# Two-layer graph attention on one core: layer 1 changed from head pairs over 1024 rows to single heads over 2048 rows

## The chip, the cores and the metric

One NeuronCore of a Trainium2 chip runs the whole kernel. The metric is the device time of one launch in microseconds, lower is better. TensorE (PE), VectorE (DVE), ScalarE (ACT), GpSimd (POOL) and the DMA queue of SyncE (SP) each run a program of their own and meet at semaphores.

## The reference

8192 nodes with 128 features, a dense 0/1 adjacency matrix of 8192 x 8192, two attention layers. Layer 1 (8 heads of 16 features) is where the change lies:

```python
h = jnp.maximum(_layernorm(x, axis=-1), 0.0)
h = node_features @ W_w.T + W_b                      # 8192 x 128, as 8 heads of 16
scores = s_src[:, :, None] + s_dst[:, None, :] + a_b[0]
scores = jax.nn.leaky_relu(scores, negative_slope=0.2)
scores = jnp.where(adjacency_matrix[None, :, :] == 0, -1e9, scores)
attn = jax.nn.softmax(scores, axis=-1)
h_agg = jnp.einsum('hij,jhd->ihd', attn, h_heads)
x = x + elu(h_agg + node_features)
```

Layer 0 has the same form with 2 heads of 64 features and runs before it. exp(leaky_relu(s_i + s_j)) is a product of a factor of i and a factor of j on either side of the sign of s_i + s_j. So the softmax sums of a row are two matrix products with 0/1 weights: the adjacency, and the adjacency where s_i + s_j is negative.

## The kernel before

The program has five stages: a prologue for layer 0, the main loop of layer 0 (which also turns the int32 adjacency into transposed fp8 bytes, `adjT8` in HBM), a prologue for layer 1, the main loop of layer 1, and a final pass (`fin_*`) that adds the residual, applies the activation and stores the output. Only the two last change in more than the order of a few exponentials.

In layer 1 the 64 blocks of 128 neighbours j are taken in 16 groups of `GJ1` = 4. A **sweep** (`Sweep`) does two heads, w.h and w.h + 1. It goes over 8 chunks of `CW` = 1024 rows i, so the loop body `chunk` runs 4 x 8 = 32 times, with 16 groups in each. One group is this:

- ACT (`side1_act`, L965) writes for the first head four 0/1 blocks of 128 x 1024 by `Sign`, whose bias is s_j; in 6 of the 16 groups (`SHARED`) it also does one block of the second head.
- DVE (`masks1`) writes the other blocks of the second head by a compare (L1005), waits for the adjacency tile, and ANDs both heads' masks with it as 1024 int32 words each (L1017).
- PE (`group`, L1052) multiplies: for each of 4 blocks j and 8 row blocks i of 128, three matmuls with an fp8 weight tile of 128 x 128 and 102 moving columns: mask of head 0, mask of head 1, adjacency (for both heads). Each of the 8 PSUM banks holds the sums of one row block, 306 columns.
- SP (`main1_sync`, L1087) loads the adjacency for 8 blocks j, 1 MB, in runs of 4 KB, once in two groups, into one of 4 slots.

The masks have `SLOTS` = 4 slots; `masks_free` counts the groups that PE has finished, `mask_ready` the ANDs, `side_act` and `side_dve` the compares. At the end of a chunk ACT copies the 8 banks to SBUF (`copy_out1`, L977), and POOL (`main1_pool`, L1116 to L1135) adds the three bf16 parts, scales, repairs empty rows, divides (a `pow` with exponent -1, L1133) and stores 128 KB. The row scores s_i of a chunk are broadcast to all partitions by DMA (L955): two tiles in turn for ACT's head, one single tile `s1bcD` for DVE's head, which SP can load only when the previous chunk's compares are done.

The order of the work is written out by hand in the loops; no planner is in it. `at(c, per, k)` gives the semaphore value for step k of chunk c.

Of the kernel before, what the change touches and what calls it, by code (L numbers as in the profile page):

```python
# [22 lines left out]
P = 128  # L23
# [11 lines left out]
JP = 8  # L35
# [6 lines left out]
AHEAD = 2  # L42
DVE0 = ((3, 0), (3, 1))
SHARED = (3, 5, 7, 9, 11, 13)
WIDE = 2
# [4 lines left out]
def gat_kernel(nc, x, adj, W1, b1, W2, b2, W3, W3T, b3, a, Ww, WwT, Wb, aw, ab, ident_in, out):  # L50
# [6 lines left out]
    NP = NB // JP  # L57
    NP0 = NB // JP0
    NW = N // CW
    NG0 = NB // GJ0  # L60
    NG1 = NB // GJ1
    XW = max(H0 * 2 * PARTS * K0, H1 * 2 * PARTS * K1)

    ctx = ExitStack()
    with ctx:
# [114 lines left out]
        r = Region(0, SLOTS * 2 * WIDE * JP * CH // 4, work)  # L180
# [180 lines left out]
        def pro_pool(p):  # L361
# [114 lines left out]
        def pro_act(p):  # L476
# [34 lines left out]
            def exps(q):  # L511
# [3 lines left out]
                for e in range(2):  # L515
                    for t in range(2):
                        power = (t + (e + 1) * p.l) % 2
                        nc.scalar.activation(bexp[:, bl, e:H:2, t], dexp[:, bl, e:H:2], ACT.Exp,  # L518
                                             scale=SLOPE if power else 1.0).then_inc(p.s["b_exp"], 1)
# [404 lines left out]
        agg_step = sem("agg_step")  # L924
        agg_stored = sem("agg_stored")


        class Sweep:

            def __init__(self, w):  # L930
                self.w, self.h = w, 2 * w
                self.c0, self.c1 = w * NW, (w + 1) * NW

        sweeps = [Sweep(w) for w in range(H1 // 2)]

        def sweep_loops(eng, chunk):

            for n, w in enumerate(sweeps):
                with eng.Fori(w.c0, w.c1 - 1) as c:
                    chunk(w, c, (w, c + 1))  # L940
                chunk(w, w.c1 - 1, (sweeps[n + 1], w.c1) if n + 1 < len(sweeps) else None)

        def pair_loops(eng, chunk):

            for n, w in enumerate(sweeps):
                with eng.Fori(0, NW // 2 - 1) as pair:
                    c = pair * 2 + w.c0
                    chunk(w, c, 0, (w, c + 1))
                    chunk(w, c + 1, 1, (w, c + 2))
                chunk(w, w.c1 - 2, 0, (w, w.c1 - 1))  # L950
                chunk(w, w.c1 - 1, 1, (sweeps[n + 1], w.c1) if n + 1 < len(sweeps) else None)

        def s1_load(w, c, who, slot=0):
            eng, dst, done = ((act, s1bcA[slot], s1A_in), (sync, s1bcD, s1D_in))[who]
            eng.dma_start(dst, s1row1[c - w.c0, w.h + who].unsqueeze(0).to_broadcast([P, CW])).then_inc(done, 16)  # L955

        def side1_act(w, c, k, slot):

            wait_alone(act, masks_free, at(c, NG1, k + 1))
            if k == SHARED[0]:  # L960
                wait_alone(act, s1D_in, at(c, 16, 16))
            blocks = [(0, j) for j in range(GJ1)] + ([(1, GJ1 - 1)] if k in SHARED else [])
            for h, j in blocks:
                s1 = (s1bcA[slot], s1bcD)[h].rearrange("p (a n) -> p a n", a=WIDE)
                last = nc.scalar.activation(mask8[k % SLOTS][h][:, :, j // PAIR, :, j % PAIR].bitcast(i8), s1, ACT.Sign,  # L965
                                            bias=s2_all[:, k * GJ1 + j, w.h + h:w.h + h + 1])
            last.then_inc(side_act, 1)

        def copy_out1(w, c):

            wait_alone(act, stage_free, at(c, 1, 1))
            for b in range(IW):
                if b < IW - 1:
                    wait_alone(act, sums_ready, at(c, IW - 1, b + 1))
                else:
                    wait_alone(act, masks_free, at(c, NG1, NG1 + SLOTS))
                nc.scalar.copy(stage1[:, b, :], bank[b][:, 0:3 * M1]).then_inc(bank_free, 1)  # L977

        def main1_act():
            act.sem_inc(bank_free, IW)  # L980
            s1_load(sweeps[0], 0, 0)
            act.wait_ge(s1A_in, 16)
            for k in range(AHEAD):
                side1_act(sweeps[0], 0, k, 0)

            def chunk(w, c, slot, following):

                for k in range(AHEAD, NG1):
                    side1_act(w, c, k, slot)
                    if k == AHEAD and following:  # L990
                        wait_alone(act, side_act, at(c, NG1, AHEAD))
                        s1_load(*following, 0, 1 - slot)
                if following:
                    wait_alone(act, s1A_in, at(c, 16, 32))
                    for k in range(AHEAD):
                        side1_act(*following, k, 1 - slot)
                copy_out1(w, c)

            pair_loops(act, chunk)

        def masks1(w, c, k):

            wait_alone(dve, masks_free, at(c, NG1, k + 1))
            for j in range(GJ1 - (k in SHARED)):
                last = nc.vector.tensor_scalar(mask8[k % SLOTS][1][:, :, j // PAIR, :, j % PAIR],  # L1005
                                               s1bcD.rearrange("p (a n) -> p a n", a=WIDE),
                                               s2_all[:, k * GJ1 + j, w.h + 1:w.h + 2], 0.0, ALU.add, ALU.is_lt, saturate=False)
            last.then_inc(side_dve, 1)
            q, part = k // PER_GROUP, k % PER_GROUP
            if part == 0:  # L1010
                wait_alone(dve, adj_in[q % SLOTS], at(c, 16 * NP // SLOTS, 16 * (q // SLOTS + 1)))
            pairs = slice(part * GJ1 // PAIR, (part + 1) * GJ1 // PAIR)
            m0 = adj8[q % SLOTS][:, :, pairs, :, :].rearrange("p a j n t -> p a (j n t)").bitcast(i32)
            for n in range(2):
                wait_alone(dve, (side_act, side_dve)[n], at(c, NG1, k + 1))
                m = mask8[k % SLOTS][n].rearrange("p a j n t -> p a (j n t)").bitcast(i32)
                nc.vector.tensor_tensor(m, m, m0, ALU.bitwise_and).then_inc(mask_ready, 1)  # L1017

        def main1_dve():
            dve.wait_ge(s1D_in, 16)  # L1020
            for k in range(AHEAD):
                masks1(sweeps[0], 0, k)

            def chunk(w, c, slot, following):
                for k in range(AHEAD, NG1):
                    masks1(w, c, k)
                if following:
                    wait_alone(dve, s1D_in, at(c, 16, 32))
                    for k in range(AHEAD):
                        masks1(*following, k)  # L1030

            pair_loops(dve, chunk)

        def main1_pe():
            pe.sem_inc(masks_free, SLOTS)

            def group(w, c, k):
                wait_alone(pe, mask_ready, at(c, 2 * NG1, 2 * (k + 1)))
# [251 lines left out]
```

## Time and profile before

| | us |
|---|---|
| median of 3 runs | 4585.44 (4574.64 to 4587.04) |
| the profiled execution's own time | 4577.14 |
| its span, first to last instruction | 4575.4 |
| up to the start of layer 1's main loop | 1821 |
| layer 1's main loop, 1821 to 4524 | 2703 |
| final pass, from 4524 | 51.4 |

Times in the profile are us from the start of the span. Busy time of an engine is the time in which at least one of its instructions ran; the mean of one instruction is longer than its share of it where neighbours overlap. "Idle before" is the time that the engine stood still ahead of an instruction, with what ended it. PEclk is the granted TensorE clock as a share of 2.4 GHz.

### The profile page before, as it was taken

How to read it: one execution, taken by the hardware profiler on the slowest of the kernel's cores; microseconds unless marked ns; L12 is line 12 of the kernel's file. 1: busy time of each engine (PE TensorE's matmuls, PEld its weight loads, DVE VectorE, ACT ScalarE, POOL GpSimd, SP SyncE). 2: the span in 40 equal slices, each digit the busy share in tenths (PEclk: the TensorE clock that was granted, in tenths of full speed). 3: DMA queues.
4: the chain of work that ended last, by engine and by line, in shares of the span. 5: the costliest groups of instructions: out<-in, count | busy, mean ns of one | idle time of the engine just before them, and what ended most of it. 6: DMA issues, size and time to landing. Idle time of an engine off the chain costs nothing.

```text
span 4575.4 us, 155237 instructions
## 1 busy us (share of the span) xinstructions
PE 3936.2 (86%) x66018; PEld 3856.3 (84%) x66018; DVE 3817.9 (83%) x4351; ACT 3566.1 (78%) x4401; POOL 1496.9 (33%) x1535
## 2 busy tenths in 40 slices
PE   4499999999999972898889988998898988888985
PEld 3499999999999962898888888988888988888985
DVE  7566666566665667999999999999999999999998
ACT  4566666666666644998899998898998988898985
POOL 6233554345433546122313213213113122122132
PEclk8799999999999986999999999999999999998997
DMA  1789899989999841333333333333333333333334
GB/s 41 106 141 155 144 141 159 151 143 142 160 142 157 133 124 58 101 123 123 106 114 123 115 114 121 110 115 120 115 119 113 120 123 106 114 125 104 123 118 178
DMA packets 418792, 565.14 MB, mean 124 GB/s; under 512 B 282078, under 2 KB 291040, under 8 KB 409888
## 3 DMA queue, kind: packets, MB, share of 16 engines
q1 hardware_dynamic: 369112, 449.38, 34.1%
q0 software_dynamic: 38832, 79.44, 16.5%
q10 hardware_dynamic: 10146, 25.63, 1.6%
q8 instruction: 603, 9.88, 0.9%
q14 instruction: 99, 0.81, 0.1%
HBM read 604.38 MB, written 84.21 MB: 150 GB/s over the span
## 4 chain that ended last, share of the span: by engine, by line
PE 36%; DVE 31%; issue 12%; ACT 11%; DMA 5%; POOL 2%; SPq 2%; POOLq 1%; DVEq 1%; ACTq 0%
PE bank L793 26%; DVE work L1005 19%; ACT work L965 10%; DVE work L1017 8%; PE bank L1052 8%; DMA work<-s_rows 3%; SPq L809 1%; DMA work<-in_adj 1%; POOL work L391 1%; DVE work L446 1%; POOLq L206 1%; PE bank L582 1%; DVE Xt L450 1%; DMA work<-work 1%; DMA work<-agg_dram 0%
## 5 line engine op out<-in xcount | busy, mean ns | idle before, releaser
L1052 PE MATMUL bank<-Xt,work 128*128 128x102 bf16 x49152 | 2396.4, 212 | 342.1 <-DVE work L1017 251.9
L1052 PEld LDWEIGHTS bank<-Xt,work 128*128 128x128 fp8e4 x49152 | 2362.3, 99 | 376.4 <-issue 367.7
L965 ACT ACTIVATE work<-work,s_all 128x1024 int8<-128x1024 f32 x2240 | 2346.5, 1149 | 181.1 <-PE bank L1052 169.0
L793 PE MATMUL bank<-Xt,work 128*128 128x195 bf16 x16384 | 1438.4, 250 | 118.4 <-DVE work L749 72.7
L793 PEld LDWEIGHTS bank<-Xt,work 128*128 128x128 fp8e4 x16384 | 1425.4, 98 | 131.4 <-issue 123.8
L1005 DVE TENSOR_SCALAR work<-work,s_all 128x1024 fp8e4<-128x1024 f32 x1856 | 1437.6, 834 | 87.8 <-DMA work<-s_rows 82.3
L673 ACT ACTIVATE work<-work,s_all 128x512 int8<-128x512 f32 x1536 | 967.4, 713 | 424.7 <-PE bank L793 364.4
L1017 DVE TENSOR_TENSOR work<-work 128x1024 int32<-128x1024 int32 x1024 | 1239.3, 1249 | 9.8 <-ACT work L965 9.5
L744 DVE TENSOR_TENSOR work<-work 128x1024 int32<-128x1024 int32 x256 | 340.1, 1329 | 499.4 <-ACT work L673 258.3
L1116 POOL TENSOR_TENSOR work<-work 128x816 f32<-128x816 f32 x32 | 101.1, 3158 | 1978.3 <-ACT work L977 1978.3
L749 DVE TENSOR_TENSOR work<-work 128x1024 int32<-128x1024 int32 x256 | 328.0, 1281 | 0.1
L727 DVE TENSOR_SCALAR work<-work,s_all 128x512 fp8e4<-128x512 f32 x512 | 274.5, 578 | 55.7 <-PE bank L793 30.5
L866 POOL TENSOR_TENSOR work<-work,Ai 128x390 f32<-128x390 f32 x60 | 53.3, 889 | 502.5 <-ACT work L691 499.2
L662 POOL DMA_DIRECT2D work<-in_adj x128 | 95.0, 744 | 225.2 <-DMA work<-work 154.4
L977 ACT COPY work<-bank 128x306 f32<-128x306 f32 x256 | 84.4, 450 | 99.0 <-PE bank L1052 99.0
L391 POOL TENSOR_TENSOR work<-work 128x256 f32<-128x256 f32 x128 | 109.3, 873 | 62.0 <-ACT work L518 41.5
L1133 POOL TENSOR_TENSOR x_in<-work,minus 128x16 f32<-128x16 f32 x32 | 113.7, 3554 | 5.7 <-POOL work L1132 5.7
L691 ACT COPY work<-bank 128x390 f32<-128x390 f32 x64 | 26.4, 498 | 107.3 <-PE bank L793 107.3
L582 PE MATMUL bank<-wcat,work 128*128 128x132 f32 (+1 forms) x256 | 43.3, 344 | 66.5 <-DVE work L456 66.4
L582 PEld LDWEIGHTS bank<-wcat,work 128*128 128x128 f32 x256 | 41.9, 248 | 67.7 <-DVE work L456 67.7
L1118 POOL TENSOR_TENSOR work<-work 128x544 f32<-128x544 f32 x64 | 89.9, 1405 | 11.4 <-POOL work L1118 5.7
L1122 POOL TENSOR_TENSOR work<-work,Ai 128x136 f32<-128x136 f32 x64 | 75.4, 1197 | 7.7 <-POOL work L1122 7.7
(100 smaller groups left out, 1454.2 us busy)
## 6 DMA issues: line engine op xcount, KB each, us to landing
work<-adjT SPq DMA_DIRECT2D x256, 1024.0 KB, 5.1
work<-in_adj POOLq DMA_DIRECT2D x128, 512.0 KB, 13.3
adjT<-work SPq DMA_DIRECT2D x64, 1024.0 KB, 5.2
work<-s_rows ACTq DMA_DIRECT2D x48, 512.0 KB, 5.7
work<-s_rows SPq DMA_DIRECT2D x32, 512.0 KB, 4.2
work<-x_dram SPq DMA_DIRECT2D x16, 512.0 KB, 7.0
work<-in_x SPq DMA_DIRECT2D x8, 512.0 KB, 9.8
work<-work SPq DMA_TRANSPOSE x256, 4.9
```

Of the source, the lines that this page charges most:

```text
L391: pool.tensor_tensor(o[:, :, :, t, 0:HD], Vv.rearrange("p b (h d) -> p b h d", h=H), bc(bexp[:, bl, 0:H, t], HD), ALU.mult)
L582: last = nc.tensor.matmul(bank[t % 4][:, b * p.VW:(b + 1) * p.VW], hT[:, (2 * t + b) * P:(2 * t + b + 1) * P], wcat[p.l][:, 0:p.VW], start ...
L673: last = nc.scalar.activation(mminus[k % SLOTS][:, h, j // PAIR, :, j % PAIR].bitcast(i8), s1bc0[slot][:, h, :], ACT.Sign, bias=s2_all[:, ...
L727: last = nc.vector.tensor_scalar(mminus[k % SLOTS][:, h, j // PAIR, :, j % PAIR], s1bc0[slot][:, h, :], s2_all[:, k * GJ0 + j, h:h + 1], 0 ...
L744: nc.vector.tensor_tensor(m, m, adj_words0(k), ALU.bitwise_and).then_inc(minus_ready0, 1)
L749: nc.vector.tensor_tensor(words0(mplus[k % SLOTS]), words0(mminus[k % SLOTS]), adj_words0(k), ALU.bitwise_xor).then_inc(plus_ready0, 1)
L793: last = nc.tensor.matmul(bank[n][:, t * PARTS * K0:(t + 1) * PARTS * K0], m[k % SLOTS][:, h, j // PAIR, i * P:(i + 1) * P, j % PAIR], X0[ ...
L965: last = nc.scalar.activation(mask8[k % SLOTS][h][:, :, j // PAIR, :, j % PAIR].bitcast(i8), s1, ACT.Sign, bias=s2_all[:, k * GJ1 + j, w.h ...
L1005: last = nc.vector.tensor_scalar(mask8[k % SLOTS][1][:, :, j // PAIR, :, j % PAIR], s1bcD.rearrange("p (a n) -> p a n", a=WIDE), s2_all[:, ...
L1017: nc.vector.tensor_tensor(m, m, m0, ALU.bitwise_and).then_inc(mask_ready, 1)
L1052: last = nc.tensor.matmul(bank[i][:, n * M1:(n + 1) * M1], mask, X1[:, b, o:o + M1], start=b == 0 and n == 0, stop=b == NB - 1 and n == 2, ...
L1133: chain(pool.tensor_tensor(rec1, ep[:, :, :, HD1], minus1[:, 0:IW * 2].rearrange("p (i h) -> p i h", h=2), ALU.pow))
```

## The change

Layer 1 now takes 4 chunks of `CW` = 2048 rows, and in each chunk the 8 heads one after the other: again 32 sweeps of 16 groups of 4 blocks j.

- Per sweep (one head) 64 masks of 128 x 2048 are made, 27 by DVE (`compare1`) and 37 by ACT. `SHARED` is now (1, 4, 7, 10, 13), the groups in which ACT does three of four. DVE ANDs 2048 words once per group (`keep1`), after it has made the compares of the next group.
- PE does per group first the adjacency: 2 of the 16 row blocks, 4 blocks j, one matmul with 408 columns each, which sums for all 8 heads. Over 8 sweeps the 16 row blocks are covered. Then 4 x 16 mask matmuls of 102 columns. This makes 6 sums in 6 banks (`SUMS`); the banks of successive sweeps are taken in rotation from the 8, and all mask sums wait for `mask_ready`, the adjacency sums don't.
- DVE reads the six banks straight from PSUM by `reduce_sum` over the three parts (`take_sums`), two of them behind the AND of group 0 of the next sweep, four behind that of group 1. ACT's copies fall away.
- POOL scales and adds into `acc_num` and `acc_den` with 8 instructions per sweep. The repair and the division move to DVE, once per chunk (`normalise1`), and the store of a chunk is one of 1 MB, but for the last chunk, which the final pass reads from SBUF.
- SP loads 1 MB of adjacency per group, in runs of 2 KB, so 512 loads instead of 256, and all broadcasts of s_i (1 MB each, 32 of them, in two tiles in turn).
- In the prologues the exponentials of a quarter are 2 instructions instead of 4.

```diff
-SHARED = (3, 5, 7, 9, 11, 13)
-WIDE = 2
+SHARED = (1, 4, 7, 10, 13)
+WIDE = 4
...
+        def on_act(k):
+            return GJ1 // 2 + (k in SHARED)
...
+        def compare1(c, h, k):
+            if k == 0:
+                wait_alone(dve, s1_in[h % 2], at(c, 16 * H1 // 2, 16 * (h // 2 + 1)))
+            wait_alone(dve, masks_free, at(c, SPAN, h * NG1 + k + 1))
+            s1 = s1bc1[h % 2].rearrange("p (a n) -> p a n", a=WIDE)
+            for j in range(on_act(k), GJ1):
+                last = nc.vector.tensor_scalar(mask8[k % SLOTS][:, :, j // PAIR, :, j % PAIR], s1,
+                                               s2_all[:, k * GJ1 + j, h:h + 1], 0.0, ALU.add, ALU.is_lt, saturate=False)
+            last.then_inc(side_dve, 1)
...
+        def take_sums(c, h, banks):
+            if 0 in banks:
+                wait_alone(dve, stage_free, at(c, H1, h + 1))
+            for t in banks:
+                if t == 1:
+                    wait_alone(dve, adj_free, at(c, SPAN, (h + 1) * NG1 + SLOTS))
+                elif t == SUMS - 1:
+                    wait_alone(dve, masks_free, at(c, SPAN, (h + 1) * NG1 + SLOTS))
                 else:
+                    wait_alone(dve, sums_ready, at(c, H1 * (SUMS - 2), h * (SUMS - 2) + (1 if t == 0 else t)))
...
+                src = sum_bank(h, t)[:, 0:4 * M1].rearrange("p (s t k) -> p s k t", t=PARTS, k=K1)
+                nc.vector.reduce_sum(dst, src, axis=AX.X).then_inc(bank_free, 1)
...
+                        if k < NG1 - 1:
+                            compare1(c, h, k + 1)
...
+                        keep1(c, h, k)
+                        if k < 2 and h > 0:
+                            take_sums(c, h - 1, ((0, 1), range(2, SUMS))[k])
...
+                        for t in range(SUMS):
+                            if k == 0:
+                                wait_alone(pe, bank_free, at(c, H1 * SUMS, h * SUMS + t + 1))
+                            if t == PER_SWEEP:
+                                wait_alone(pe, mask_ready, at(c, SPAN, h * NG1 + k + 1))
...
+                                        adj8[k % SLOTS][:, i // IB, j // PAIR, i % IB * P:(i % IB + 1) * P, j % PAIR],
+                                        XA[:, b, :, 1, :], start=b == 0, stop=b == NB - 1, skip_group_check=True)
...
+                            wait_alone(sync, adj_free, at(c, SPAN, h * NG1 + k + 1))
+                            wait_alone(sync, mask_ready, at(c, SPAN, h * NG1 + k + 1 - SLOTS))
+                            adj_load(c, h, k)
...
+                pool.tensor_tensor(stageA, stageA, bc(Ai[:, pair, :], K1), ALU.mult)
+                pool.tensor_tensor(stageM[:, :, 0, :], stageM[:, :, 0, :], bc(Ci[:, rows, h], K1), ALU.mult)
+                chain(pool.tensor_tensor(stageM[:, :, 1, :], stageM[:, :, 1, :], bc(Ai[:, rows, h], K1), ALU.mult))
+                pool.tensor_tensor(acc_num[:, own, :, :], acc_num[:, own, :, :], stageA[:, :, :, 0:HD1], ALU.add)
+                pool.tensor_tensor(acc_den[:, own, :], acc_den[:, own, :], stageA[:, :, :, HD1], ALU.add)
+                chain(pool.tensor_tensor(stageM[:, :, 0, :], stageM[:, :, 0, :], stageM[:, :, 1, :], ALU.subtract))
+                pool.tensor_tensor(acc_num[:, :, h, :], acc_num[:, :, h, :], stageM[:, :, 0, 0:HD1], ALU.add)
+                chain(pool.tensor_tensor(acc_den[:, :, h], acc_den[:, :, h], stageM[:, :, 0, HD1], ALU.add))
...
             for t in range(NF + 1):
+                if t == 2:
+                    normalise1(NR - 1)
+                    dve.wait_ge(agg_ready, NR)
```

## Rows read from the trace of the kernel before

**Rows 1.** Busy time by stage: stretch, its length, each engine, PEclk, DMA share, GB/s

```profile
1821.00:4524.00 2703.00, 2396.43 (x49152) 2362.32 (x49152) 2600.38 (x2881) 2423.47 (x2492) 640.76 (x465) 0.95 0.35 114
4524.00:4575.40 51.40, 0.00 (x0) 0.00 (x0) 36.32 (x32) 10.01 (x13) 17.57 (x15) 0.53 0.88 329
```

**Rows 2.** Groups of instructions, 1821 to 4524: count, busy us, mean ns, idle before

```profile
L1052 PE MATMUL bank<-Xt,work 128*128 128x102 bf16 x49152 | 2396.4, 212 | 342.1 <-DVE work L1017 251.9 <-issue 81.2 <-ACT work L977 8.0
...
L965 ACT ACTIVATE work<-work,s_all 128x1024 int8<-128x1024 f32 x2240 | 2346.5, 1149 | 181.1 <-PE bank L1052 169.0 <-DMA work<-s_rows 6.0
L1005 DVE TENSOR_SCALAR work<-work,s_all 128x1024 fp8e4<-128x1024 f32 x1856 | 1437.6, 834 | 87.8 <-DMA work<-s_rows 82.3 <-PE bank L1052 5.5
L1017 DVE TENSOR_TENSOR work<-work 128x1024 int32<-128x1024 int32 x1024 | 1239.3, 1249 | 9.8 <-ACT work L965 9.5
```

**Rows 3.** Order of time in mid-chunk: start us, length us, engine, line, count

```profile
2649.27 2.07 DVE L1005 TENSOR_SCALAR work<-work,s_all 128x1024 fp8e4<-128x1024 f32 x3
...
2649.49 8.98 PE L1052 MATMUL bank<-Xt,work 128*128 128x102 bf16 x192 [0.20 <-DVE work L1017]
...
2651.26 2.34 DVE L1017 TENSOR_TENSOR work<-work 128x1024 int32<-128x1024 int32 x2
2653.53 2.73 DVE L1005 TENSOR_SCALAR work<-work,s_all 128x1024 fp8e4<-128x1024 f32 x4
2656.18 2.34 DVE L1017 TENSOR_TENSOR work<-work 128x1024 int32<-128x1024 int32 x2
```

**Rows 4.** Order of time, from the end of that chunk into the next

```profile
2667.47 2.74 DVE L1005 TENSOR_SCALAR work<-work,s_all 128x1024 fp8e4<-128x1024 f32 x4 [4.03 <-DMA work<-s_rows]
...
2670.14 4.13 POOL L1116 TENSOR_TENSOR work<-work 128x816 f32<-128x816 f32 x1 [60.94 <-ACT work L977]
2672.40 6.46 DVE L1005 TENSOR_SCALAR work<-work,s_all 128x1024 fp8e4<-128x1024 f32 x4
2672.88 6.68 PE L1052 MATMUL bank<-Xt,work 128*128 128x102 bf16 x96 [4.72 <-DVE work L1017]
...
2694.04 36.77 ACT L965 ACTIVATE work<-work,s_all 128x1024 int8<-128x1024 f32 x35 [2.30 <-PE bank L1052]
```

**Rows 5.** Order of time in layer 0: narrower masks, an AND alone, wider matmuls

```profile
1617.58 3.79 ACT L673 ACTIVATE work<-work,s_all 128x512 int8<-128x512 f32 x6 [1.72 <-PE bank L793]
...
1620.34 1.23 DVE L744 TENSOR_TENSOR work<-work 128x1024 int32<-128x1024 int32 x1 [11.54 <-DMA work<-work]
1621.48 0.89 DVE L727 TENSOR_SCALAR work<-work,s_all 128x512 fp8e4<-128x512 f32 x2
...
1623.64 44.23 PE L793 MATMUL bank<-Xt,work 128*128 128x195 bf16 x512 [0.68 <-DVE work L749]
```

**Rows 6.** DVE's groups by shape, whole span: one longer two-input instruction

```profile
L606 DVE TENSOR_TENSOR work<-work 128x1560 f32<-128x1560 f32 x1 | 1.8, 1785 | 0.0
```

**Rows 7.** Order of time in layer 1's prologue: DVE reading PSUM

```profile
1757.94 1.54 DVE L456 TENSOR_TENSOR work<-bank,ball 128x288 f32<-128x288 f32 x4
...
1759.81 0.46 DVE L456 TENSOR_TENSOR work<-bank,ball 128x288 f32<-128x288 f32 x1 [0.33 <-PE bank L582]
```

**Rows 8.** POOL's groups in the final pass, 4524 to 4546

```profile
L1122 POOL TENSOR_TENSOR work<-work,Ai 128x136 f32<-128x136 f32 x2 | 0.8, 428 | 0.2 <-POOL work L1122 0.2
L1125 POOL TENSOR_TENSOR work<-work 128x272 f32<-128x272 f32 x1 | 0.8, 757 | 0.3 <-POOL work L1122 0.3
L1134 POOL TENSOR_TENSOR x_in<-work,x_in 128x256 f32<-128x256 f32 x1 | 0.6, 623 | 0.2 <-POOL x_in L1133 0.2
```

**Rows 9.** DMA, 1821 to 4524: queue's packets, MB, share; loads, us to landing

```profile
q1 hardware_dynamic: 73152, 281.04, 31.4%
...
work<-adjT SPq DMA_DIRECT2D x252, 1024.0 KB, 5.1
```

**Rows 10.** GB/s in 40 slices of 0 to 60 us (x loads, runs of 1 KB)

```profile
GB/s 0 56 336 303 277 245 342 344 345 349 339 124 0 0 0 0 0 0 0 0 0 0 0 0 0 5 0 0 0 0 0 0 11 0 0 0 44 0 0 0
```

**Rows 11.** Order of time: the last DVE instruction of the final pass

```profile
4570.74 1.23 DVE L1193 SCALAR_TENSOR_TENSOR work<-work 128x1024 f32<-128x1024 f32 x1
```

More of the change, by code:

```diff
@@ L34 @@
 PAIR = 2
-JP = 8
 JP0 = 16
@@ L513, in exps @@
                 act.wait_ge(p.s["shifted"], q + 1)
[L515 to L519, printed above, removed]
+                for t in range(2):
+                    nc.scalar.activation(bexp[:, bl, 0:H, t], dexp[:, bl, 0:H], ACT.Exp,
+                                         scale=SLOPE if (t + p.l) % 2 else 1.0).then_inc(p.s["b_exp"], 1)
                 for v in (Ai, Ci):
@@ L924, in gat_kernel @@
         agg_step = sem("agg_step")
+        agg_summed = sem("agg_summed")
+        agg_ready = sem("agg_ready")
+        agg_dve = sem("agg_dve")
         agg_stored = sem("agg_stored")
[L928 to L966, printed above, removed]
-            last.then_inc(side_act, 1)
@@ L969, in copy_out1 @@
[L969 to L974, printed above, removed]
-                else:
[L976 to L1017, printed above, removed]
@@ L1019, in main1_dve, with sum_bank @@
-        def main1_dve():
[L1020 to L1032, printed above, removed]
+        def sum_bank(h, t):
+            return bank[(SUMS * h + t) % 8]
@@ new lines, in on_act, with side1_act @@
+        def on_act(k):
+            return GJ1 // 2 + (k in SHARED)
+        def side1_act(c, h, k):
+            wait_alone(act, masks_free, at(c, SPAN, h * NG1 + k + 1))
+            s1 = s1bc1[h % 2].rearrange("p (a n) -> p a n", a=WIDE)
+            for j in range(on_act(k)):
+                last = nc.scalar.activation(mask8[k % SLOTS][:, :, j // PAIR, :, j % PAIR].bitcast(i8), s1, ACT.Sign,
+                                            bias=s2_all[:, k * GJ1 + j, h:h + 1])
+            last.then_inc(side_act, 1)
@@ new lines, in main1_dve, with span, following @@
+        def main1_dve():
+            def span(c, before):
+                for h in range(H1):
+                    for k in range(NG1):
+                        if k < NG1 - 1:
+                            compare1(c, h, k + 1)
+                        elif h < H1 - 1:
+                            compare1(c, h + 1, 0)
+                        else:
+                            following(c)
+                        keep1(c, h, k)
+                        if k < 2 and h > 0:
+                            take_sums(c, h - 1, ((0, 1), range(2, SUMS))[k])
+                        elif k < 2 and before is not None:
+                            take_sums(before, H1 - 1, ((0, 1), range(2, SUMS))[k])
+                        if k == NORM_AT and h == 0 and before is not None:
+                            normalise1(before)
+            def following(c):
+                if not (isinstance(c, int) and c == NR - 1):
+                    compare1(c + 1, 0, 0)
+            compare1(0, 0, 0)
+            span(0, None)
+            with dve.Fori(1, NR - 1) as c:
+                span(c, c - 1)
+            span(NR - 1, NR - 2)
+            take_sums(NR - 1, H1 - 1, range(SUMS))
@@ L1093, in main1_sync, with span @@
-            s1_load(sweeps[0], 0, 1)
-            chunk(sweeps[0], 0, True)
-            for w in sweeps:
-                with sync.Fori(max(w.c0, 1), w.c1) as c:
-                    chunk(w, c, False)
+            def span(c, first, last):
+                for h in range(H1):
+                    for k in range(NG1):
+                        if not (first and h == 0 and k < SLOTS):
+                            wait_alone(sync, adj_free, at(c, SPAN, h * NG1 + k + 1))
+                            wait_alone(sync, mask_ready, at(c, SPAN, h * NG1 + k + 1 - SLOTS))
+                            adj_load(c, h, k)
+                        if k == SLOTS and not (last and h == H1 - 1):
+                            if not (first and h == 0):
+                                wait_alone(sync, side_act, at(c, SPAN, h * NG1))
+                                wait_alone(sync, side_dve, at(c, SPAN, h * NG1))
+                            if h < H1 - 1:
+                                s1_load(c, h + 1)
+                            else:
+                                s1_load(c + 1, 0)
@@ new lines, in span @@
+            def span(c, last):
+                pool.memset(acc_den, 0.0)
+                pool.memset(acc_num, 0.0).then_inc(agg_step, 1)
+                wait_alone(pool, agg_step, at(c, 3 * H1 + 1, 1))
+                for h in range(H1):
+                    sweep(c, h)
+                pool.sem_inc(agg_summed, 1)
+                if not last:
+                    wait_alone(pool, agg_ready, at(c, 1, 1))
+                    pool.dma_start(agg_dram[:, bass.ds(c * IW, IW), :],
+                                   acc_num.rearrange("p i h d -> p i (h d)")).then_inc(agg_stored, 16)
@@ L1137, in main1_pool @@
                     wait_alone(pool, agg_stored, at(c, 16, 16))
+            with pool.Fori(0, NR - 1) as c:
+                span(c, False)
+            span(NR - 1, True)
         outv = out.rearrange("(b p t) d -> p b (t d)", p=P, t=PAIR)
```

220 lines of the change are left out of this document (118 added, 102 removed).

## The prediction, made before the changed kernel was timed

> **What bounds the kernel now.** I read the busy times by stage first. Layer 1's main loop takes 2703 of 4577 us; its engines are busy 2600 (DVE), 2423 (ACT) and 2396 us (PE) [rows 1]. So DVE is nearly full, and the other two are close behind. Per chunk (2703 / 32 = 84.5 us) DVE works 81.3 and stands 3.2; nearly all of the standing is the wait for the broadcast of s_i into its single tile, 82.3 us in all [rows 2].
>
> Next, the order of time in mid-chunk, with POOL idle. Three compares take 2.07 us and four 2.73, so one costs 0.66 and about 0.09 is overlap at the end. From one pair of ANDs to the next are 4.92 us; less four compares that leaves 2.28, or 1.14 per AND [rows 3]. A chunk has 58 compares and 32 ANDs: 38.3 + 36.5 = 74.8 us. The other 6.5 of the 81.3 come where POOL runs: behind the chunk's end four compares took 6.46 instead of 2.73 while POOL worked [rows 4]. A matmul of 102 columns comes every 8.98 / 192 = 46.8 ns [rows 3], so a chunk's 1536 need 71.9 at the full clock; 2396 / 32 = 74.9 were spent. The 3.0 between them fit the granted clock, 0.95 over the loop [rows 1], and lie behind the boundary: 96 matmuls took 6.68 us there instead of 4.49, after 4.72 idle [rows 4]. The sum 74.8 + 6.5 + 3.2 = 84.5 closes with DVE alone: it sets the end.
>
> **The change, engine by engine, per sweep of 2048 rows.** There are 32 sweeps before and after, with the same number of mask elements.
>
> DVE compares: 512 wide, two in 0.89 less 0.09 give 0.40 each [rows 5]; 1024 wide, 0.66. The second 512 columns cost 0.26, so 2048 wide is 0.66 + 0.52 = 1.18; no saving from width would be 1.32. 27 x 1.18 = 31.9.
>
> DVE ANDs: one alone of 1024 takes 1.23 [rows 5], a two-input instruction of 1560 takes 1.785 [rows 6], so 1.04 ns per element, and 2048 words cost 1.14 + 1.06 = 2.20 (at most 2.28). 16 x 2.20 = 35.2.
>
> DVE reading PSUM: a read of 288 elements repeats in (1.54 - 0.46) / 3 = 0.36 us [rows 7]; 408 elements add 0.12, so 0.48, six of them 2.9. The trace has no reduce over three parts 17 words apart. Below 0.36 it can't be, being longer than that row's; above I take twice, 0.96. I keep 0.48, nearest to the row.
>
> DVE dividing: per chunk eight instructions of 512 elements (0.70, from 1.23 less 512 x 1.04 ns), one of 2048 (2.3), three short ones (0.3 each), eleven waits for its own result (estimated 0.15): 10.5. Three of four lie in the loop: 1.0 per sweep.
>
> DVE against POOL: 6.5 us were lost over 640.76 / 31 = 20.7 us of POOL per chunk [rows 1], 0.31 per us. POOL now has three multiplies (0.86 each), a subtraction (0.76), two adds (0.62) [rows 8] and two short adds (0.4): 5.4, or 6.4 at the in-loop price (20.7 against 17.57 in the final pass [rows 1]). The `pow` and four other steps are gone. Loss 6.4 x 0.31 = 2.0; between 0 and all of it, 6.4.
>
> The wait for s_i goes: two tiles in turn, loaded ahead. DVE's sum: 31.9 + 35.2 + 2.9 + 1.0 + 2.0 = **73.0**.
>
> ACT: 35 of 1024 in 36.77 is 1.05 each [rows 4], 512 wide 3.79 / 6 = 0.62 with the overlap off [rows 5]; 0.43 for 512 columns, so 2048 is 1.05 + 0.86 = 1.91, at most 2.10. 37 x 1.91 = **70.7**. The eight copies and its DMA issue go, so nothing interrupts the masks.
>
> PE: 64 x 16 mask matmuls x 46.8 = 47.9. A matmul of 195 columns takes 44.23 / 512 = 86.4 ns [rows 5], thus 93 columns are 39.6 ns, 0.43 each, and 408 columns 177 ns; four narrow ones took 187. 128 x 0.177 = 22.7. Sum 70.6 at the full clock. To it comes a new wait for banks. Sums 2 and 3 of a sweep use the banks that DVE empties right behind its AND of group 0; sums 4 and 5 need banks that it empties behind group 1's AND: 1.0 (two reads) + 2.4 (two compares) + 2.2 + 0.5 = 6.1 us after the AND of group 0. PE, with its adjacency done ahead, reaches sum 4 about 1.5 after that AND; if it is 3 behind, at 4.4. The wait is 1.7 to 4.6; I take 2.5. It is shorter than the 4.72 of before, so of the 3.0 at the low clock I leave 1.5. PE: 70.6 + 2.5 + 1.5 = **74.6**.
>
> Does DVE wait for PE in turn? Its reads of banks 0 and 1 stand behind the AND of group 0, with its next compares queued behind them, and need PE's group 15 of the sweep before. PE takes 4.4 a group, DVE 4.6 or, where ACT has three of the four blocks, 3.4, so PE is up to 3 behind its masks there. But the adjacency sums come first in a group, so bank 1 is final 1.4 after PE begins group 15, some 3 before it ends it: it is there when DVE asks. The other four are read 4.6 later. I count nothing; without that cover it would be up to 3 a sweep.
>
> SP: 512 loads instead of 256, and all s_i broadcasts in the same queue. A load waits for PE's adjacency matmuls and DVE's AND four groups earlier, so it has about two groups (9 us) to land; before, 5.1 us for 1 MB in 4 KB runs [rows 9]. Runs of 1 KB went at 340 GB/s [rows 10], 3.1 us per MB, below the 4.7 of a group. Nothing is added. ACT may be up to four groups ahead of PE and needs 4.4 of them, so its wait for a free slot is loose too.
>
> So two engines end together, DVE at 73.0 and PE at 74.6, with ACT at 70.7; I take **75.0** per sweep, 32 x 75.0 = 2400.
>
> Edges: the first broadcast is 1 MB instead of 0.5 (about +2), the first group's masks and AND are twice as wide (+4), the last sweep's PE tail and reads +4: +10. Final pass: DVE gains the division (10.5) behind the first two tiles; before, the loads set part of its pace (it stood 15 of 51 us, 51.4 less 36.3 busy [rows 1]), its last instruction starting at 4570.74 [rows 11]. Half is absorbed: 51.4 + 5 = 56. The prologues' exponentials save under 1, hidden: 0.
>
> Sum: 1821 + 2400 + 10 + 56 + 1.7 (time outside the span) = **4289**, against 4577.1 of the same execution. The median shown, 4585.4, is 8 above that, so the forecast made against it would be 4297; I give 4290. About 0.3% (14 us) can be told from no change.
>
> **Rivals.**
> *POOL holds DVE up for whole instructions.* What the rows show: a compare beside POOL costs up to 0.95 us more [rows 4]. If each of the eight POOL steps stops DVE for all its length, the loss is 6.4 instead of 2.0: DVE 77.4, 2.4 x 32 = 77 us over the 75.0, **4366**. For: DVE is nearly always in an instruction that could clash. Against: only 0.31 was lost per us before. The Trainium skill (page SBUF — State Buffer, section SBUF: two separate sides) says that the two engines contend for one port pair, an exclusive lock held for the full instruction. By that rule a fully blocked DVE gives this rival's time; the trace's 0.31 speaks for less, as if part of POOL's time did not use the port.
>
> *PSUM is read slowly.* Twice 0.48 per read: DVE 75.9, with coupling 78, **4385**.
>
> *ACT's time goes by elements.* 2.10 each: 77.7, a little coupling, 79, **4417**. Against: two widths show a fixed part of 0.19.
>
> *The clock or the bank wait is worse.* PE stands 4.6 instead of 2.5 and keeps the 3.0: 78.2, **4392**.
>
> *Loads come late: the slower side.* Before, 31.4% of 16 engines over 2703 us for 73152 packets is 186 ns per run of 4 KB [rows 9]. If a run of 2 KB costs the same, 32 runs an engine are 5.9 us per group, and every group waits for its load: 512 x 5.94 = 3041, total **4930**. It decides from 84.5 / 16 = 5.28 us per load, 165 ns per run. Against: the 1 KB runs at 340 GB/s, 48 ns each, though read from another layout.
>
> *The widening saves nothing* (1.32 a compare, 2.28 an AND): DVE 78.1, 79 with coupling, **4417**.
>
> **Chances.** Forecast (4240 to 4340) 0.58; POOL lock 0.12; slow PSUM reads 0.07; ACT by elements 0.05; PE's waits 0.06; nothing from width 0.03; loads late 0.05; the rest 0.04 below 4240, where the engines don't couple (73.0 x 32 gives 4225). The range 4215 to 4400 leaves out the late loads, half of the rivals at 4417, and a little below: 2 in 10. Faster: all but the late loads and a mixture of several rivals, 0.93; same 0.02; slower 0.05.
>
> **What would show it.** Per sweep: compares repeating in 1.18, ANDs in 2.20, PSUM reads in 0.48, ACT masks in 1.91, adjacency matmuls in 177 ns. No wait of DVE for s_i or adjacency; PE waiting once a sweep for a PSUM bank, some 2.5 us, at sum 4. DVE busy about 97% of the loop, PE about 96%. DMA share near 0.6. Wrong if a wait of DVE or PE for the adjacency load appears, if ACT is the one that never stands, or if the loop is over 2500 us.

## The result and the profile after

The changed kernel takes 4267.6 us (median of 4 runs, 4262.5 to 4271.5) against 4586.2; the ratio is 0.9308, 95% interval 0.9287 to 0.9329. Forecast were 4290, in a range of 4215 to 4400. The profiled execution has a span of 4263.7 us and took 4265.4.

Busy time by stage, columns as in [rows 1]:

```profile
1821.00:4212.00 2391.00, 2265.93 (x36864) 1892.33 (x36864) 2368.24 (x1604) 2253.24 (x1184) 476.73 (x267) 0.98 0.74 241
4212.00:4263.70 51.70, 0.00 (x0) 0.00 (x0) 43.06 (x44) 8.46 (x8) 0.00 (x0) 0.50 0.73 271
```

The loop ends with PE's last matmul at 4206.1, so it lasts 2385 us instead of 2703 (74.5 per sweep instead of 84.5), and the final pass takes 57.6 instead of 51.6 (both counted from PE's last matmul). All of the gain lies in the loop. DVE is busy 74.0 us a sweep and stands half a us, where it stood 3.2 before; PE's granted clock is 0.98 instead of 0.95. Nearly all of DVE's standing lies at the two ends of the loop. In a sweep in the middle it never stops: its busy time, the third, is 73.00 of 73.00 us.

```profile
2500.00:2573.00 73.00, 70.55 (x1161) 58.99 (x1158) 73.00 (x49) 70.75 (x38) 14.77 (x8) 1.00 0.76 247
```

Groups of the same stretch, beside [rows 2]:

```profile
L939 ACT ACTIVATE work<-work,s_all 128x2048 int8<-128x2048 f32 x1184 | 2253.2, 1993 | 121.1 <-PE bank L1068 114.9 <-DMA work<-s_rows 5.9
L1068 PE MATMUL bank<-Xt,work 128*128 128x102 bf16 x32768 | 1585.8, 209 | 104.2 <-DVE work L986 61.8 <-DVE work L970 40.7
...
L970 DVE TENSOR_TENSOR work<-work 128x2048 int32<-128x2048 int32 x512 | 1211.6, 2366 | 3.8 <-ACT work L939 3.8
L957 DVE TENSOR_SCALAR work<-work,s_all 128x2048 fp8e4<-128x2048 f32 x864 | 1112.7, 1320 | 5.1 <-DMA work<-s_rows 5.1
L1061 PE MATMUL bank<-Xt,work 128*128 128x408 bf16 x4096 | 839.1, 346 | 51.0 <-PEq L1045 36.8 <-issue 14.2
```

What DVE waited for before (82.3 us for the broadcast of s_i) is down to 5.1, the very first one. PE waits for DVE, and ACT for PE; DVE waits for ACT 3.8 us in all and for PE 3.5, in a loop of 2385.

Order of time in mid-sweep, beside [rows 3]:

```profile
2603.58 1.61 PE L1061 MATMUL bank<-Xt,work 128*128 128x408 bf16 x8
2603.87 2.47 DVE L957 TENSOR_SCALAR work<-work,s_all 128x2048 fp8e4<-128x2048 f32 x2
2605.03 3.04 PE L1068 MATMUL bank<-Xt,work 128*128 128x102 bf16 x64
2606.27 2.28 DVE L970 TENSOR_TENSOR work<-work 128x2048 int32<-128x2048 int32 x1
2607.91 1.62 PE L1061 MATMUL bank<-Xt,work 128*128 128x408 bf16 x8
2608.20 43.72 ACT L939 ACTIVATE work<-work,s_all 128x2048 int8<-128x2048 f32 x23 [0.44 <-PE bank L1068]
2608.47 2.47 DVE L957 TENSOR_SCALAR work<-work,s_all 128x2048 fp8e4<-128x2048 f32 x2
2609.37 3.04 PE L1068 MATMUL bank<-Xt,work 128*128 128x102 bf16 x64
```

Take starts, not lengths, since neighbours overlap. Two compares take 2606.27 - 2603.87 = 2.40, so 1.20 each; the AND 2608.47 - 2606.27 = 2.20. PE's period is 2607.91 - 2603.58 = 4.33 a group, with 1.46 for eight wide matmuls (182 ns) and 2.88 for 64 narrow ones (45 ns). ACT's masks repeat in 43.72 / 23 = 1.90.

The boundary between sweeps, beside [rows 4]:

```profile
2646.23 1.05 DVE L986 TENSOR_REDUCE x_in<-bank 128x136 f32<-128x408 f32 x2
...
2649.60 2.27 DVE L970 TENSOR_TENSOR work<-work 128x2048 int32<-128x2048 int32 x1
...
2651.80 2.03 DVE L986 TENSOR_REDUCE work<-bank 128x136 f32<-128x408 f32 x4
2652.51 2.30 PE L1068 MATMUL bank<-Xt,work 128*128 128x102 bf16 x32 [2.51 <-DVE work L986]
...
2661.42 2.27 POOL L1137 TENSOR_TENSOR w<-w,x_in 128x16 f32<-128x16 f32 x1
```

PE stands 2.51 us for the fifth bank, until the first of the four later reads has ended. A PSUM read repeats in (2.03 - 1.05) / 2 = 0.49. Once PE runs again, DVE is slowed by POOL as before, only less: the two next compares take 2.86 instead of 2.47. POOL's add of 16 elements took 2.27 us here; with DVE idle, at the end of the loop, the same line takes 0.23:

```profile
4209.73 0.23 POOL L1137 TENSOR_TENSOR w<-w,x_in 128x16 f32<-128x16 f32 x1
```

DMA in the loop, 1821 to 4206, beside [rows 9]:

```profile
q1 hardware_dynamic: 272832, 566.27, 73.0%
...
work<-adjT SPq DMA_DIRECT2D x508, 1024.0 KB, 5.3
```

Twice the bytes, and a load still lands in 5.3 us. No wait of PE or DVE for the adjacency is in the groups. The DMA share is 0.73, above the 0.6 that was forecast.

The last chunk's division on DVE in the final pass, from 4221.20 to 4232.10, has the 2048-wide multiply as its last step:

```profile
4229.81 2.29 DVE L1008 TENSOR_TENSOR work<-work,w 128x2048 f32<-128x2048 f32 x1
```

### The profile page after: what moved, and what is told of

Read it like the earlier page. It is cut to its first block, busy times and chain, and to the rows that moved or that the text cites. A ratio compares the mean times of both kernels' runs of the same rounds, so it can differ in the third digit from the quotient of the medians.

```text
span 4263.7 us, 128357 instructions
## 1 busy us (share of the span) xinstructions
PE 3808.5 (89%) x53730; PEld 3390.3 (80%) x53730; DVE 3589.0 (84%) x3087; ACT 3392.6 (80%) x3073; POOL 1309.4 (31%) x1322
## 4 chain that ended last, share of the span: by engine, by line
PE 66%; ACT 12%; issue 9%; DVE 9%; POOL 2%; DMA 1%; SPq 1%; POOLq 1%; DVEq 0%; ACTq 0%
PE bank L789 33%; PE bank L1068 22%; ACT work L939 11%; PE bank L1061 10%; DVE work L957 2%; DVE work L970 2%; POOL work L389 1%; DVE work L444 1%; POOLq L204 1%; DVE Xt L448 1%; PE bank L578 1%; SPq L805 0%; DVE work L986 0%; DMA work<-adjT 0%; PE bank L558 0%
## 5 line engine op out<-in xcount | busy, mean ns | idle before, releaser
L939 ACT ACTIVATE work<-work,s_all 128x2048 int8<-128x2048 f32 x1184 | 2253.2, 1993 | 121.1 <-PE bank L1068 114.9
L1068 PEld LDWEIGHTS bank<-Xt,work 128*128 128x128 fp8e4 x32768 | 1548.0, 98 | 206.4 <-issue 126.3
L1068 PE MATMUL bank<-Xt,work 128*128 128x102 bf16 x32768 | 1585.8, 209 | 104.2 <-DVE work L986 61.8
L789 PEld LDWEIGHTS bank<-Xt,work 128*128 128x128 fp8e4 x16384 | 1431.8, 99 | 127.8 <-issue 119.9
L970 DVE TENSOR_TENSOR work<-work 128x2048 int32<-128x2048 int32 x512 | 1211.6, 2366 | 3.8 <-ACT work L939 3.8
L957 DVE TENSOR_SCALAR work<-work,s_all 128x2048 fp8e4<-128x2048 f32 x864 | 1112.7, 1320 | 5.1 <-DMA work<-s_rows 5.1
L1061 PE MATMUL bank<-Xt,work 128*128 128x408 bf16 x4096 | 839.1, 346 | 51.0 <-PEq L1045 36.8
L740 DVE TENSOR_TENSOR work<-work 128x1024 int32<-128x1024 int32 x256 | 333.8, 1304 | 485.9 <-ACT work L669 270.1
L1061 PEld LDWEIGHTS bank<-Xt,work 128*128 128x128 fp8e4 x4096 | 370.8, 97 | 322.7 <-issue 64.6
L1133 POOL TENSOR_TENSOR x_in<-x_in,Ai 128x272 f32<-128x272 f32 x32 | 45.3, 1416 | 1831.5 <-DVE work L986 1831.5
L745 DVE TENSOR_TENSOR work<-work 128x1024 int32<-128x1024 int32 x256 | 331.2, 1294 | 0.1
L1135 POOL TENSOR_TENSOR work<-work,Ai 128x272 f32<-128x272 f32 x32 | 84.9, 2653 | 0.0
L864 POOL TENSOR_TENSOR w<-work 128x390 f32<-128x390 f32 x60 | 75.8, 1263 | 10.7 <-POOL work L863 10.7
## 6 DMA issues: line engine op xcount, KB each, us to landing
work<-s_rows ACTq DMA_DIRECT2D x16, 512.0 KB, 10.9
```

Source lines behind the costliest of these rows:

```text
L740: nc.vector.tensor_tensor(m, m, adj_words0(k), ALU.bitwise_and).then_inc(minus_ready0, 1)
L745: nc.vector.tensor_tensor(words0(mplus[k % SLOTS]), words0(mminus[k % SLOTS]), adj_words0(k), ALU.bitwise_xor).then_inc(plus_ready0, 1)
L789: last = nc.tensor.matmul(bank[n][:, t * PARTS * K0:(t + 1) * PARTS * K0], m[k % SLOTS][:, h, j // PAIR, i * P:(i + 1) * P, j % PAIR], X0[ ...
L939: last = nc.scalar.activation(mask8[k % SLOTS][:, :, j // PAIR, :, j % PAIR].bitcast(i8), s1, ACT.Sign, bias=s2_all[:, k * GJ1 + j, h:h + 1])
L957: last = nc.vector.tensor_scalar(mask8[k % SLOTS][:, :, j // PAIR, :, j % PAIR], s1, s2_all[:, k * GJ1 + j, h:h + 1], 0.0, ALU.add, ALU.is ...
L970: nc.vector.tensor_tensor(m, m, words1(adj8[k % SLOTS]), ALU.bitwise_and).then_inc(mask_ready, 1)
```

## Experiments

The leading theory after this profile: **DVE alone sets the sweep** (74.0 busy of 74.5). The rival is the prediction's own picture: PE's path with its bank wait ends level with DVE or behind it. Medians are of 4 or 5 runs. The kernel before was timed beside each set, at 4575 to 4586, so differences below about 10 us between sets say nothing.

The traces hold a sharper measure: the time from one sweep's first PSUM read to the next sweep's. In the changed kernel:

```profile
2646.23 1.05 DVE L986 TENSOR_REDUCE x_in<-bank 128x136 f32<-128x408 f32 x2
...
2719.41 1.06 DVE L986 TENSOR_REDUCE x_in<-bank 128x136 f32<-128x408 f32 x2
```

That is 73.18 us. There are 27 such distances within a chunk; they differ by at most 0.03 and their mean is 73.19. I call it the steady sweep. The three distances across a chunk boundary are 84.1, which is the division's 10.9 more. (The 74.5 above is the loop over 32, with the divisions and both ends in it.)

**One more us on each engine in turn.** The first two edits (the lines that allocate the spare tile are left out):

```diff
+            if k == 8:
+                nc.vector.tensor_scalar(spare8, s1[:, 0:3], s2_all[:, 0, h:h + 1], 0.0, ALU.add, ALU.is_lt, saturate=False)
             for j in range(on_act(k), GJ1):
```

> The changed kernel with one more DVE compare of 1536 columns per sweep, into a tile that nobody reads. Nothing else changes. It costs about 0.94 us (1.20 less 512 columns at 0.26), 32 times. If DVE alone sets the sweep: all of it shows, 4268 + 30 = 4298 (at least 4292). If PE with its bank wait sets the end and DVE follows: under 10 us, 4268 to 4277.

4298.3 us, 30.7 more: all of it shows. The steady sweep is 74.11, 0.92 more for the 0.94 added.

```diff
+            if k == 8:
+                nc.scalar.activation(spare8.bitcast(i8), s1[:, 0:3], ACT.Sign, bias=s2_all[:, 0, h:h + 1])
             for j in range(on_act(k)):
```

> The changed kernel with one more ACT mask of 1536 columns per sweep, into a tile that nobody reads: 1.47 us, 32 times. ACT is busy 70.4 of 74.5 us a sweep. If DVE alone sets the sweep: under 10 us, 4268 to 4277. If ACT sets it in part (its masks arrive just in time): 15 to 47 us more.

4270.3, 2.7 more of 47 added. The steady sweep is 73.18, unchanged.

```diff
-                            for j in range(GJ1):
+                            for j in [*range(GJ1)] * (2 if k == 8 and t < PER_SWEEP else 1):
```

> The changed kernel with the 8 adjacency matmuls of one group of each sweep issued twice, so that this group is counted twice in those sums: 1.45 us of PE, 32 times. If DVE alone sets the sweep: under 10 us, 4268 to 4277, PE busier by 46 us and standing as much less. If PE's path sets it: 40 to 46 us more, 4308 to 4314.

4269.7, 2.1 more of 46 added. PE's busy time over the whole span rose by 35 us (3808.5 to 3843.3), less than the 46 expected, and its standing before the mask matmuls fell from 104.2 to 73.2. The steady sweep is 73.21; only the three chunk boundaries grew, by 3.5 us in all.

By the ratios to the kernel before, which was faster beside this set (4575.3), the three come to 32, 13 and 7 us more, with intervals of some 14 us either way; the steady sweep decides. Only DVE's time shows there, and the rival falls.

**PE's bank wait taken away.**

```diff
-                            take_sums(c, h - 1, ((0, 1), range(2, SUMS))[k])
+                            take_sums(c, h - 1, (range(SUMS), ())[k])
...
-                            take_sums(before, H1 - 1, ((0, 1), range(2, SUMS))[k])
+                            take_sums(before, H1 - 1, (range(SUMS), ())[k])
```

> The changed kernel with all six PSUM reads behind the AND of group 0, instead of two there and four behind group 1. PE's wait for the fifth bank (2.51 us in the sweep shown) goes, its matmuls of group 1 come 2 us later for DVE's AND. If DVE alone sets the sweep: 4263 to 4272, no change, with PE's wait on the PSUM reads gone and its wait on the AND grown. If the bank wait was on the path: 1 to 2.5 us a sweep less, 4190 to 4236. A third case, DVE now waiting for PE's last sums: 0 to 1 us a sweep more, up to 4300.

4272.0, no change; the steady sweep is 73.18. The matmuls' group in its loop:

```profile
L1068 PE MATMUL bank<-Xt,work 128*128 128x102 bf16 x32768 | 1583.3, 209 | 103.6 <-DVE work L970 99.4
```

The wait for the PSUM reads (61.8 us in the changed kernel) is gone and the one for DVE's AND has grown from 40.7 to 99.4. PE stands as long as before: it waits for DVE in either place.

**A block from DVE to ACT.**

```diff
-SHARED = (1, 4, 7, 10, 13)
+SHARED = (1, 4, 6, 9, 11, 14)
```

> The changed kernel with ACT doing three of four blocks in six groups, (1, 4, 6, 9, 11, 14), instead of five: per sweep DVE has one compare less (1.20), ACT one mask more (1.90). If DVE alone sets the sweep and ACT has room (72.3 of 74.4): all of it shows, 4268 - 38 = 4230. If ACT's masks now come too late for DVE's AND (72.3 against DVE's 73.2): only a part, 4240 to 4268, with waits of DVE for ACT.

4235.7 (ratio to before 0.9255, 0.9237 to 0.9272): 32 less of the 38 by the medians, 24 by the ratios, and faster than the changed kernel (0.9308, intervals apart). The steady sweep is 72.11, 1.08 less for the 1.20 taken away. DVE's waits for ACT are still only 5.8 us:

```profile
L939 ACT ACTIVATE work<-work,s_all 128x2048 int8<-128x2048 f32 x1216 | 2304.2, 2007 | 40.4 <-PE bank L1068 34.5 <-DMA work<-s_rows 5.9
...
L970 DVE TENSOR_TENSOR work<-work 128x2048 int32<-128x2048 int32 x512 | 1211.9, 2367 | 5.8 <-ACT work L939 5.8
```

ACT now stands only 40.4 us in the whole loop, less than the 61 that one more mask per sweep would take (32 x 1.90). By that count the step can be made once; seven groups were not run.

**POOL's part.** In the changed kernel the eight instructions of `sweep` are left out; only the waits and increments stay.

```diff
                 wait_alone(pool, bank_free, at(c, H1 * SUMS, (h + 1) * SUMS + 8))
-                rows = bass.ds(c * IW, IW)
...
-                chain(pool.tensor_tensor(acc_den[:, :, h], acc_den[:, :, h], stageM[:, :, 0, HD1], ALU.add))
                 pool.sem_inc(stage_free, 1)
...
-                wait_alone(pool, agg_step, at(c, 3 * H1 + 1, 1))
+                wait_alone(pool, agg_step, at(c, 1, 1))
```

> The changed kernel without POOL's eight instructions per sweep (the sums of layer 1 are not scaled and added up; DVE's division still runs). DVE's own instructions are 71.5 us a sweep, its busy time 74.0, so POOL costs it 2.5. If DVE alone sets the sweep down to that: 4268 - 80 = 4188. If PE's path (69.3 plus the bank wait of 2.5 and about 1 at the lower clock, 72.8) is next and holds it: 4268 - 51 = 4217.

4198.2, 69 less, between the two cases stated. DVE's busy time over the whole span fell from 3589.0 to 3509.7, 2.5 per sweep, as worked out; some 8 us were given back in waits of DVE for PE (6.2 before compares, where there were none, and 5.6 before PSUM reads, where there were 3.5). The steady sweep is 70.51, which is DVE's own instructions (27 x 1.20 + 16 x 2.20 + 6 x 0.49 = 70.5): within a sweep POOL costs 2.7.

The same in the kernel before:

```diff
                     wait_alone(pool, bank_free, at(c, IW, 2 * IW))
-                    chain(pool.tensor_tensor(s3[:, :, 1:3, :], s3[:, :, 4:6, :], s3[:, :, 1:3, :], ALU.subtract))
...
                     pool.sem_inc(stage_free, 1)
-                    chain(pool.tensor_tensor(ep, ep, ep2, ALU.add))
...
-                    chain(pool.tensor_tensor(agg_sb, ep[:, :, :, 0:HD1], bc(rec1, HD1), ALU.mult))
```

> The kernel before the change, without POOL's arithmetic at the end of each chunk (what is stored of layer 1's sums is stale). By the rows of before POOL costs DVE 6.5 us a chunk. If DVE alone set the end before: 4581 - 208 = 4373. If another engine takes over at once (PE with 74.9 and its boundary waits, ACT with 73.5 of masks and its copies): a loss of only 30 to 100 us, 4480 to 4550.

4423.5 against 4584.3 beside it: 161 less of the 208, between the two cases. Its groups:

```profile
L1005 DVE TENSOR_SCALAR work<-work,s_all 128x1024 fp8e4<-128x1024 f32 x1856 | 1275.4, 750 | 90.6 <-DMA work<-s_rows 71.0 <-PE bank L1052 19.4
L1017 DVE TENSOR_TENSOR work<-work 128x1024 int32<-128x1024 int32 x1024 | 1205.0, 1217 | 42.1 <-ACT work L965 40.9
```

Against [rows 2], compares are 162 us shorter and ANDs 34, 6.1 a chunk, so 6.5 was nearly right as a price. But DVE now waits 40.9 us for ACT (before 9.5) and 19.4 for PE (before 5.5): with the drag gone, the old division of blocks leaves DVE waiting for both, for ACT most. Its standing grew by 35 in all, and 196 less 35 is the 161.

**The width of the compares.**

```diff
+                for a in (0, 2):
-                last = nc.vector.tensor_scalar(mask8[k % SLOTS][:, :, j // PAIR, :, j % PAIR], s1,
+                    last = nc.vector.tensor_scalar(mask8[k % SLOTS][:, a:a + 2, j // PAIR, :, j % PAIR], s1[:, a:a + 2],
...
```

> The changed kernel with each DVE compare of 2048 columns issued as two of 1024: what the width of the compares brings DVE. 27 x (2 x 0.66 - 1.20) = 3.2 us a sweep. If DVE alone sets it: 4268 + 104 = 4372. If the gain came mainly from elsewhere and DVE has room: under 30 us.

4375.0, 107 more, and a steady sweep of 76.62, 3.43 more: each compare carries a fixed part, and half as many of them save it.

**The adjacency product in one matmul.**

```diff
+                                    for g in range(4):
-                                        acc[:, 0:H1 * PARTS * K1].rearrange("p (h k) -> p h k", h=H1),
+                                            acc[:, g * M1:(g + 1) * M1].rearrange("p (h k) -> p h k", h=2),
...
-                                        XA[:, b, :, 1, :], start=b == 0, stop=b == NB - 1, skip_group_check=True)
+                                            XA[:, b, 2 * g:2 * g + 2, 1, :], start=b == 0 and g == 0, stop=b == NB - 1 and g == 3,
...
```

> The changed kernel with each adjacency matmul of 408 columns issued as four of 102, as before the change. By the trace of before four narrow ones cost 187 ns and a wide one was to cost 177; in the changed kernel's mid-sweep a wide one takes 181 and a narrow one 45.1, so four take 180. If the second holds: PE no busier (within 10 us) and the time the same, 4263 to 4275. If the first holds: PE busier by 30 to 41 us, the time still the same where DVE sets it, up to 4300 where PE does.

4265.9, no change; the steady sweep is 73.19. The adjacency group's busy time in its loop:

```profile
L1062 PE MATMUL bank<-Xt,work 128*128 128x102 bf16 x16352 | 853.5, 209 | 16.1 <-DVE work L986 9.5 <-issue 6.7
```

853.5 instead of 839.1; over the whole span PE is 12.8 us busier, a little over the 10 stated, far from the 30 to 41. One wide matmul in place of four is worth 0.4 us a sweep to PE and nothing to the kernel.

**The wait for s_i, before the change.**

```diff
-            if k == SHARED[0]:
-                wait_alone(act, s1D_in, at(c, 16, 16))
...
+            act.wait_ge(s1D_in, 16)
...
-                    wait_alone(dve, s1D_in, at(c, 16, 32))
...
-                    if q == 1 and not first:
-                        wait_alone(sync, side_dve, at(c, NG1, 0))
-                        wait_alone(sync, side_act, at(c, NG1, 0))
-                        s1_load(w, c, 1)
```

> The kernel before the change, with the single s_i tile of DVE's head loaded once at the start and never again (its masks are made from the first chunk's scores). DVE's wait for that load, 82 us in all, goes. If the wait is on the path: 4581 - 82 = 4499. If ACT's bank copies, which stand at the same boundary, take its place: 4540 to 4581.

4486.7 against 4584.3: 98 less by the medians, so the wait was on the path. DVE's standing of [rows 2], 97.6 us, fell to 12.8: of the 82.3 for s_i only the first load's 4.9 is left, and of the 9.5 for ACT and 5.5 for PE 2.5 and none. The two profiled spans differ by 87.8 (4575.4 to 4487.6), which these 85 nearly fill; the other 10 of the medians lie within their spread (4479 to 4500).

**Loads in shorter runs.**

```diff
-            sync.dma_start(adj8[k % SLOTS].rearrange("p a j n t -> p (a j n t)").bitcast(u8), adj8_v[c, k]).then_inc(adj_in[k % SLOTS], 16)
+            src = adjT8.rearrange("g p (q j) n -> q p g (j n)", j=GJ1 // PAIR)[k][:, :, h % 4 * 512:(h % 4 + 1) * 512]
...
```

> The changed kernel with the same 1 MB per group loaded in runs of 512 bytes from 16 row chunks instead of 2 KB from 4 (the bytes are those of other rows, so the sums are of a shuffled matrix). In the changed loop 73.0% of 16 engines over 2385 us for 272832 packets are 102 ns per 2 KB run, before it was 186 per 4 KB: 18 fixed and 84 per 2 KB. If that line holds, 512 bytes take 39 ns, 128 of them an engine 5.0 us a group against 4.65: loads come late and set the end, 512 x 5.0, about 4440. If the share counts time in which an engine only waits (the first four loads ran at 390 GB/s, 2.7 us each), 3.8 to 4.6 a group and no change, 4263 to 4275. [...]

4273.6, no change. Its DMA totals, 1821 to 4206:

```profile
q1 hardware_dynamic: 1053120, 566.27, 87.5%
```

That is 87.5% x 16 x 2385 / 1053120 = 32 ns per run, 4.1 us a group, under the 4.65. The line through the two older points said 39. It was drawn through averages, and these hold a tail of long runs and some packets of other sizes: taken singly in this queue, the median run of 4 KB takes 159 ns (before), of 2 KB 84 (changed kernel), of 512 bytes 27 (here). So the prediction's 186 ns for 4 KB was no price of a run, and a load of the changed kernel needs 32 x 84 ns = 2.7 us of an engine, far from the 5.9 of the late loads. With 512 bytes a load lands in 7.3 us instead of 5.3. The steady sweep is still 73.19; but DVE waits once for the adjacency (1.3 us), and two of the three chunk boundaries take 86.2 instead of 84.1.

**The two rearrangements together** (the edits of the sixth shared group and of all six reads at once):

> The changed kernel with six shared groups and all six PSUM reads behind group 0's AND. The first gave 4236 alone, the second nothing alone. In the first PE still waited 38 us for banks. If DVE alone sets it: 4236, within 8. If PE's bank wait had become part of it: 4210 to 4226. If DVE now waits for PE's last sums: 4240 to 4260.

4237.6 (0.9239, 0.9221 to 0.9256), with a steady sweep of 72.17: the same as the sixth group alone.

## Why the prediction was right

The argument added up each engine's instructions per sweep. DVE's part of it holds (us per sweep, from the rows):

| | before | forecast | measured |
|---|---|---|---|
| compares | 38.3 | 31.9 | 32.4 (27 x 1.20) |
| ANDs | 36.5 | 35.2 | 35.2 (16 x 2.20) |
| PSUM reads | 0 | 2.9 | 2.9 (6 x 0.49) |
| division | 0 | 1.0 | 1.0 (10.9 x 3 / 32) |
| lost to POOL | 6.5 | 2.0 | 2.5 (74.0 less the four above) |
| standing | 3.2 | 2.0, for PE | 0.5 |
| sweep | 84.5 | 75.0 | 74.5 |

The 2.0 in the forecast column is the 75.0 less DVE's 73.0: it stood for PE, taken as the later engine. Of the 10.0 saved, 5.9 are compares: 4 x 0.66 = 2.6 because ACT, freed of the PSUM copies, takes more blocks, and 3.3 by width, which the split compares confirm (107 us). ANDs give 1.3, POOL 4.0 and the standing 2.7; reads and division cost 3.9.

ACT: 1.90 per mask against 1.91. PE: 4.33 x 16 = 69.3 at the full clock against 70.6, the narrow matmuls coming every 45 ns against 46.8, the wide ones 182 against 177. The 46.8 was read wrongly: 8.98 us runs to the end of the last of the 192 matmuls, and by their starts they repeat every 45.9. The bank wait of 2.5 stands in the profile as 2.51, and in the mean 61.8 / 28 = 2.2 where it occurs. The slack for loads, and the cover for DVE's PSUM reads, were as argued; DVE waited 3.5 us for a sum, once.

What was wrong is the order at the top: the forecast had PE at 74.6 as the later one, DVE at 73.0, "two engines end together". DVE was at 74.0 and PE's 69.3 left room; PE's waits were waits for DVE, as the added PE work and the removed bank wait show. That 75.0 came so near is partly luck. DVE's own part, steady sweep and division, is 73.19 + 1.02 = 74.2, so DVE's sum was 1.2 too low (0.5 in the compares, 0.7 in POOL's cost), and the 2.0 added for PE, which cost the kernel nothing, covered that. Had I read PE's wait as a cost, I would have mended the wrong thing: the read order was worth nothing, moving one compare to ACT 32 us.

The rival of POOL holding DVE up for whole instructions did not come in size: 2.5 lost over the loop and 2.7 in a steady sweep, not 6.4. Part of its picture is visible, though. POOL's busy time per sweep was 14.9 us, not the 6.4 of the forecast: its small adds stretched from 0.23 to 2.2 us. So the two engines do block one another, and POOL paid more of it than DVE: alone, POOL's eight steps are 4.5 us, of which 2.5 reached DVE. In the run with both rearrangements one of these adds falls beside a compare and takes 1.21 us, and beside the ANDs they take 2.3:

```profile
2649.96 1.21 POOL L1137 TENSOR_TENSOR w<-w,x_in 128x16 f32<-128x16 f32 x1
...
2655.46 2.30 POOL L1140 TENSOR_TENSOR w<-w,work 128x16 f32<-128x16 f32 x1
```

The Trainium skill (page SBUF — State Buffer, section SBUF: two separate sides) has this as a lock held for the full instruction. The stretched adds agree with it: 2.2 us is one AND, 1.2 one compare. Why not all of POOL's 4.5 us reached DVE is not shown by any run here.

Slow PSUM reads (0.49 each), ACT by elements (1.90, not 2.10), nothing from width (1.20, not 1.32) and late loads did not occur. The edges came to 10, as forecast (2385 less 32 x 73.19 and 3 x 10.9); the final pass to 57.6 for 56. So the 24 us between 4289 and the profiled 4265.4 lie almost wholly in the 2400 for the sweeps, which took 2375.

## What to carry to other kernels

When three engines are within a few per cent of each other, price every instruction of each by its repeat distance and sum per engine. Here the highest sum was the time, and the waits of the others that ended on that engine were no cost. An added microsecond on each engine in turn tells in three runs which sum that is, and where the medians are too noisy, the distance between two sweeps in the trace shows it. When a change frees one engine (here ACT of its copies), the division of work should be done again: one block more to ACT beat the changed kernel by 0.6% (ratios) to 0.7% (medians).

## What was not expected

An adjacency product of 408 columns costs PE the same as four of 102 (182 against 4 x 45 ns): in this stream the weights load while matmuls run (64 weight loads take 3.07 us beside the 3.04 of their 64 matmuls, from 2604.85), and a quarter of the loads saves almost nothing. A load of 1 MB in runs of 512 bytes took 7.3 us to land instead of 5.3, at 32 ns a run, and the steady sweep did not change. POOL's adds of 16 elements last about as long as the DVE instruction beside them (2.3 us by an AND, 1.2 by a compare, 0.23 with DVE idle).
